# Running the gate and up projections of an expert block as one group on TensorE

**Trace summary.** One profiled execution on the slowest core, in us unless ns is written; L12 is line 12 of the kernel. 1 busy time (PEld: TensorE's weight loads), 2 busy tenths in 40 slices (PEclk: granted clock), 3 DMA queues, 4 the chain that ended last, 5 costly groups with the idle time before them and its releaser, 6 DMA issues.

```text
span 447.8 us, 6054 instructions
## 1 busy us (share of the span) xinstructions
PE 401.5 (90%) x1749; PEld 263.9 (59%) x1749; DVE 328.8 (73%) x620; ACT 236.9 (53%) x478; POOL 253.9 (57%) x352
## 2 busy tenths in 40 slices
PE   7798999999899999958885899999999999976895
PEld 6576788555555555626772456666665666653554
DVE  5998779999999999889877268548546411048994
ACT  5624683566676767569973222332333222349883
POOL 5474028577888997236614466976985463124641
PEclk9999999999999999998985899999999999999998
DMA  6900006365546565000024898999999985150011
GB/s 215 415 32 0 1 1 220 114 218 189 164 172 229 190 202 195 0 2 2 1 94 151 272 350 284 325 364 357 322 337 359 322 301 193 42 181 1 23 37 36
DMA packets 23664, 77.39 MB, mean 173 GB/s; under 512 B 3440, under 2 KB 7920, under 8 KB 20176
## 3 DMA queue, kind: packets, MB, share of 16 engines
q1 hardware_dynamic: 20336, 69.94, 44.1%
q0 software_dynamic: 2208, 6.03, 4.1%
q10 hardware_dynamic: 1088, 1.05, 0.7%
HBM read 71.76 MB, written 5.24 MB: 172 GB/s over the span
## 4 chain that ended last, share of the span: by engine, by line
PE 50%; DVE 27%; issue 12%; POOL 4%; ACT 3%; DMA 3%; SPq 0%; DVEq 0%; POOLq 0%; ACTq 0%
PE bank L1990 9%; PE bank L2021 9%; PE bank L2001 9%; DVE hx L1295 5%; PE bank L1770 5%; DVE fw L1084 4%; DVE bw L1087 3%; PE bank L1615 2%; PE bank L1617 2%; PE bank L1616 2%; PE bank L2012 2%; DVE fw L1092 2%; PE bank L1692 2%; DVE gl L1574 2%; PE bank L1839 1%
## 5 line engine op out<-in xcount | busy, mean ns | idle before, releaser
L1770 PE MATMUL bank<-hx,w2raw 128*128 128x512 f32 x128 | 67.2, 607 | 4.2 <-DVE hx L1295 3.3
L1510 DVE TENSOR_TENSOR hm<-bank,sl 128x512 f32<-128x512 f32 x23 | 15.8, 689 | 66.1 <-PE bank L2001 36.3
L808 ACT ACTIVATE rl<-bank 128x512 f32<-128x512 f32 x64 | 38.1, 595 | 37.9 <-PE bank L1617 37.1
L1615 PE MATMUL bank<-xlhi,w1hi 128*128 128x512 f32 x64 | 49.3, 771 | 0.0
L1990 PE MATMUL bank<-gu,xbT 128*128 128x512 f32 x92 | 45.4, 617 | 2.1 <-issue 1.6
L1295 DVE TENSOR_TENSOR hx<-bank,cwb 128x512 f32<-128x512 f32 x64 | 42.0, 658 | 3.1 <-ACT bank L812 2.9
L2021 PE MATMUL bank<-dn,hT 128*128 128x256 f32 x184 | 43.5, 379 | 0.4 <-ACT hT L931 0.4
L2021 PEld LDWEIGHTS bank<-dn,hT 128*128 128x128 f32 x184 | 34.9, 190 | 14.7 <-issue 11.1
L2001 PE MATMUL bank<-gu,xbT 128*128 128x512 f32 x92 | 43.3, 593 | 0.0
L589 POOL DMA_INDIRECT y_rows<-yb,dest_i x23 | 24.5, 1066 | 32.9 <-ACT yb L937 28.8
L937 ACT ACTIVATE yb<-bank 128x256 f32<-128x256 f32 x23 | 8.8, 384 | 60.8 <-PE bank L2021 60.8
(11 more groups left out here) (307 smaller groups left out, 961.3 us busy)
## 6 DMA issues: line engine op xcount, KB each, us to landing
gu<-in_gu SPq DMA_DIRECT2D x22, 1024.0 KB, 7.8
cwb<-cw_rows SPq DMA_DIRECT2D x32, 512.0 KB, 4.0
dn<-in_dn SPq DMA_DIRECT2D x23, 512.0 KB, 5.3
traw<-in_t SPq DMA_DIRECT2D x3, 1024.0 KB, 7.1
w1raw<-in_w SPq DMA_DIRECT2D x8, 256.0 KB, 4.7
w2raw<-in_w SPq DMA_DIRECT2D x8, 256.0 KB, 4.4
kT<-in_kt SPq DMA_DIRECT2D x4, 256.0 KB, 5.1
x<-in_x SPq DMA_DIRECT2D x2, 512.0 KB, 6.8
```

The lines of the kernel that those rows point to most:

```text
L808: act.activation(rl[:, u % 3, :], bank[u % 4][:], ACT.Relu).then_inc(sem("r_ready"), 1)
L1615: pe.matmul(out, lhs[0], rhs[0], start=start, stop=False)
L1770: pe.matmul(bank[4 + s][:], w2raw[:, e // 4 % 2, e % 4, :], hx[:, 0, u % 4, :], start=(e == 0), stop=(e == E0 - 1), skip_group_check=True) ...
```

**Starting point.**

| what | value |
|---|---|
| time, median of three | 450.16 us |
| the profiled execution's own time | 449.55 us |
| span of the profile | 447.8 us |
| TensorE busy, whole span | 401.5 us (90%) |
| VectorE, ScalarE, GpSimd busy | 328.8, 236.9, 253.9 us |
| chain that ended last: gate L1990, up L2001, down L2021 | 9% each |
| a ScalarE copy 128x256 out of PSUM (L937) | 384 ns |
| mean granted clock of TensorE | 0.973 |

**Computes.**

```python
def _L2_ffn_ref(hidden_states, gate_weight, gate_up_proj, down_proj):
    ...
    top_v, top_i = jax.lax.top_k(probs, top_k)
    top_v = top_v / top_v.sum(axis=-1, keepdims=True)
    ...
    def expert_step(acc, inp):
        gu, dp, w = inp
        gate, up = jnp.split(x @ gu.T, 2, axis=-1)
        hidden = jax.nn.silu(gate) * up
        y = hidden @ dp.T
        return (acc + w[:, None] * y, None)
```

**Patch.** The functions `gate` and `up` become one, `gate_up`. In each step of the loop the up projection of block b runs right behind its gate projection, ahead of the transposes of block b - 1 and b + 1, where before it ran behind them and directly ahead of down of block b - 1. The waits move with the matmuls. The other engines' programs are as before.

```diff
-            def gate(b):
+            def gate_up(b):
                 pe.wait_ge(sem("xbT_ready"), b + 1)
-                if b == HALVED:
-                    pe.wait_ge(sem("half_in"), 16)
-                else:
+                if b != HALVED:
                     pe.wait_ge(sem(f"gu_in{b % RING}"), 16 * (b // RING + 1))
                 wait(pe, sem("hm_ready"), b - 1)
                 if b in (4, 10, 16):
                     ternary_total((4, 10, 16).index(b))
-                for k in range(KC):
-                    ins = pe.matmul(bank[2 * (b % 2)][:], xbT[:, b % 2, k, :], gu[:, b % RING, k, 0:I2],
-                                    start=(k == 0), stop=(k == KC - 1))
-                ins.then_inc(sem("gate_done"), 1)
-
-            def up(b):
-
-                if b == HALVED:
-                    pe.wait_ge(sem(f"gu_in{b % RING}"), 16)
-                if b in (4, 10, 16):
-                    pe.wait_ge(sem("tsum_read"), (4, 10, 16).index(b) + 1)
-                for k in range(KC):
-                    ins = pe.matmul(bank[2 * (b % 2) + 1][:], xbT[:, b % 2, k, :], gu[:, b % RING, k, I2:2 * I2],
-                                    start=(k == 0), stop=(k == KC - 1))
-                ins.then_inc(sem("up_done"), 1)
+                for up in range(2):
+                    if b == HALVED:
+                        pe.wait_ge(sem(f"gu_in{b % RING}" if up else "half_in"), 16)
+                    if up and b in (4, 10, 16):
+                        pe.wait_ge(sem("tsum_read"), (4, 10, 16).index(b) + 1)
+                    for k in range(KC):
+                        ins = pe.matmul(bank[2 * (b % 2) + up][:], xbT[:, b % 2, k, :], gu[:, b % RING, k, up * I2:up * I2 + I2],
+                                        start=(k == 0), stop=(k == KC - 1))
+                    ins.then_inc(sem("up_done" if up else "gate_done"), 1)
...
             for b in range(NB + 1):
                 if b < NB:
-                    gate(b)
+                    gate_up(b)
                 if b >= 1:
                     turn_block_hidden(b - 1)
                 if b + 1 < NB:
                     turn_block(b + 1)
-                if b < NB:
-                    up(b)
                 if b >= 1:
                     block_down(b - 1)
```

**Outcome.** The kernel now needs 1.5% more time.

The changed kernel takes 456.50 us (median of five runs, 455.32 to 457.38) against 450.11 us before (five runs, 448.98 to 450.48): a ratio of 1.0148 with a 95% interval of 1.0124 to 1.0173, or 6.4 us more. The forecast was 458.8 us in a range of 455.3 to 461.8.

A forecast was written before the change was run, and what follows sets the result against it. The prediction took TensorE to bound the kernel through the expert blocks. A gap of 0.4 us per block over 22 blocks, 8.8 us, of which one or two early blocks may hide theirs, led to 458.8 us, range 455.3 to 461.8.

The forecast's parts named there:

- TensorE bounds the stage, and nothing is taken from its work: Expert blocks: TensorE is busy 10.00 of 10.00 us, 5.82 us per block without a gap; the change removes no work.
- Grouping gate and up saves nothing by itself: Gate and up matmuls: both keep their order of passes and their own weight loads, so grouping saves nothing.
- The trip of transposes, copy and weight load: Before down: transposes about 0.4, copy 0.38, weight load 0.2, about 1.0 to 1.1 us against 0.65; gap 0.4 per block.
- The second copy and the input copy stay covered: ScalarE's copies: the second ends while down's first half runs; the input copy for the next gate is covered by down.
- 22 steps of 0.4 us, 8.8 us, less only what one or two early blocks hide: Over 22 blocks the gaps sum to 8.8 us; one or two early blocks may hide theirs behind transfers.
- way to the other side: Strongest counter-case: no gap opens, up ends 0.65 us earlier, frees weight buffers, removes roughly 1 us of stalls: 449.2 us.
- A chance of 0.93 for slower and 0.04 for the same: Whole kernel: predicted 458.8 us, with chances of 0.03 faster, 0.04 same and 0.93 slower.

The follow-up runs named there:

- the changed kernel with the lighter load: The changed kernel with only the gate half of the gate and up weights loaded from the fourth block on: 455.76 us, ratio 1.0120.

**Why the prediction was right, and where its size was off.**

The main cause: the change took the up projection out from between the transposes of the hidden block and the down projection that needs ScalarE's copies of them. The trip from the first transpose through ScalarE's copy and down's weight load to down takes 0.95 us (321.82 - 320.87 in the trace after), and only 0.66 us of transposes were left to cover it. TensorE, which had run through the expert blocks with only two waits for weights, loses 0.36 us in every usual step: 5.82 became 6.18, and the kernel went from 450.11 to 456.50 us. Two runs show that it is this. With gate and up still one group but the hidden transposes put ahead of it, the step was 5.82 us again and the kernel took 451.15 us where before took 451.12. With gate and up apart and only the hidden transposes moved to stand directly ahead of down, the step was 6.40 us and the kernel took 460.33 us: the cover fell by another 0.22 us, to 0.44, and the step grew by just that.

Point by point:

- *TensorE bounds the stage, and nothing is taken from its work.* Right. Its instruction count is the same and the lost time shows at the end in full: from the gate of block 0 to the last down the stage grew from 385.23 - 248.24 = 136.99 to 392.84 - 249.21 = 143.63 us, by 6.64, and the median by 6.4. Matmul busy time, however, rose from 401.5 to 407.7 us with no work added, so it doesn't show where the loss is. The Trainium skill, Perfetto Trace Analysis, Identifying the Most-Contended Engine, warns that the matmul busy share is no good measure of how close a kernel is to the limit, because matmuls are pipelined. The trace agrees: it shows 90% before and after, though 6.4 us were lost.
- *Grouping gate and up saves nothing by itself.* Right: with the hidden transposes first the step was 5.82 us, neither less nor more.
- *The trip of transposes, copy and weight load would take 1.0 to 1.1 us against 0.65, a gap of 0.4.* Right in kind, slightly too large: 0.95 us, a gap of 0.29 and 0.07 more in down, together 0.36. The forecast counted a weight load that starts 0.2 ahead of its matmul; after this wait the two records start 0.03 apart (321.79 and 321.82). The first pass of down shows 0.45 us after the gap and 0.38 where down follows other matmuls directly, so part of the weight load's price may stand there instead; no run separates it from what else a wait may cost TensorE.
- *The second copy and the input copy stay covered.* Right in the usual step: the input copy ends at 321.83 + 0.39 = 322.22 in the trace, and the next gate starts at 323.62. It failed once: the forecast covered the input copy by down, and in the first step there is no down, so the gate of block 1 waits 0.47 us for that copy.
- *22 steps of 0.4 us, 8.8 us, less only what one or two early blocks hide.* This is the term that was mis-sized. From the down of block 1 to that of block 22, 21 steps, the change would have cost 19 x 0.365 for the usual ones, 0.59 for the one that has no input transposes as cover, and 0.07 for the last, together 7.6 us. It cost 6.43 (127.10 against 120.67), since the kernel before waited for weights at block 15 (a step of 6.95 us from down to down) and the longer steps gave that transfer its time. With only half of the gate and up weights loaded from the fourth block on, that wait was absent in the old order too, and the change of order cost 7.58 us. At the start, from the gate of block 0 to the down of block 1, the two kernels took 16.32 and 16.53 us. The changed one reached the down of block 0 0.81 us later after its first gate (10.35 against 9.54), with its gap and the wait for the input copy. The next step was 0.60 us shorter (6.18 against 6.78), because the kernel before waited in it 0.72 us for weights, at block 2. That share differs from run to run, though: the changed kernel with the lighter load had such a wait of 0.73 us at the same block, whose weights were whole. The forecast named these transfer stalls only in its way to the other side, and as about 1 us; they lengthened two steps by 0.96 and 1.13 us, and they belong in the main sum, as time that the gap would take over. It allowed for one or two early blocks; the larger of the two was at block 15. The sum also stands 0.2 us above the forecast time: 450.16 + 8.8 is 459.0, not 458.8.
- *The way to the other side: up ends earlier, so its weight buffer is free sooner.* This could not happen. The queue that issues the loads takes them in order, and each load of gate and up stands behind a load for down that waits for `d_done`: in the trace after, down's load is issued at 317.77 and gate and up's at 318.87, behind the end of down and not of up. The stalls went because the steps grew, not because buffers came free: with gate and up as one group, the hidden transposes ahead of it and steps of 5.82 us, the wait at block 15 was there again.
- *A chance of 0.93 for slower and 0.04 for the same.* The time rose by 1.5%, clear of the noise, so slower is what came. But 458.8 itself is only 1.9% above 450.16: for a reader who counts a change under 2% as none, the forecast's own number was "the same", and 0.04 for that was too low.

**What to carry to other kernels.**

In a loop in which one engine makes a value, another copies it, and the first needs it back, the work that stands between is a cover: measure the trip (here 0.95 us) and keep at least that much independent work between, whatever order looks tidier. If two pieces should run together, move the producer ahead of both rather than leave it right before its consumer. When a gap is added to every step, subtract from its sum the waits that the steps already had, as on transfers that have the step to land in.

**What the runs showed that was not expected.**

- A group of matmuls that starts after a wait holds TensorE longer: down held 1.72 to 1.73 us when it followed other matmuls directly and 1.80 us after a gap of 0.29 or of 0.51, the same for both lengths. The Trainium skill, TensorE: Matmul & The Clock Gate, Step-by-step: what each phase is for, says that a stream of matmuls hides each one's drain behind the next one's fill and that an isolated one can't; the measured price here is 0.07 to 0.08 us per gap. Whether the drain is what it consists of, no run here shows.
- The view of waits put only 0.8 us on ScalarE's copy in the changed kernel, the gaps before the last two downs, for a wait that recurs in 22 steps. In a usual step the modelled end of the input transposes (321.31 + 0.38 = 321.69) leaves 0.13 us of the gap of 0.29 as idle time, and no releaser is named. With gate and up apart and the hidden transposes directly ahead of down, it named that copy in 23 places, 8.0 us in all. The modelled ends of the matmuls ahead cover a part of a gap: the distance from start to start shows it, the idle time doesn't.
